# Twelve short fills after the first normalised x, in place of two long ones at the start of three attention stages

### What is the reference?

```python
xn = _layernorm(x)                         # queries; layer 0: keys and values too
q, k, v = xn @ Wq, kv @ Wk, kv @ Wv        # 16 heads of 16
attn = softmax(q @ k.T / sqrt(16))         # 512 x 512 per head
x = x + gate * (attn @ v) @ Wo
```

### What was edited?

The fill of the rows of ones is cut by slot and half into twelve pieces. GpSimd waits for the first normalised x (`s.xn`) before the first piece. The counts that it waits for afterwards follow.

```diff
                 nc.gpsimd.memset(a.V[:, :, :, :, DH:VW], 1.0).then_inc(s.const, 1)
                 pool.wait_ge(s.const, 1)
-                nc.gpsimd.memset(a.kr[KR:HALF], 1.0).then_inc(s.const, 1)
-                pool.wait_ge(s.const, 2)
-                nc.gpsimd.memset(a.kr[HALF + KR:P], 1.0).then_inc(s.const, 1)
-                pool.wait_ge(s.const, 3)
+                pool.wait_ge(s.xn, 1)
+                for r in range(RING):
+                    for j in range(2):
+                        rows = slice(j * HALF + KR, j * HALF + HALF)
+                        nc.gpsimd.memset(a.kr[rows, r], 1.0).then_inc(s.const, 1)
+                pool.wait_ge(s.const, 1 + 2 * RING)
                 if causal:
                     nc.gpsimd.memset(a.mask_q[:], 0.0).then_inc(s.const, 1)
-                    pool.wait_ge(s.const, 4)
+                    pool.wait_ge(s.const, 2 + 2 * RING)
                     nc.gpsimd.memset(a.mask_k[:], 0.0).then_inc(s.const, 1)
-                    pool.wait_ge(s.const, 5)
+                    pool.wait_ge(s.const, 3 + 2 * RING)
```

### What does the profiler show before the change?

One profiled execution on the slowest core, in us unless ns is written; L12 is line 12 of the kernel. 1 busy time (PEld: TensorE's weight loads), 2 busy tenths in 40 slices (PEclk: granted clock), 3 DMA queues, 4 the chain that ended last, 5 costly groups with the idle time before them and its releaser, 6 DMA issues. The chain is left out here.

```text
span 3906.9 us, 60337 instructions
## 1 busy us (share of the span) xinstructions
PE 3308.5 (85%) x21162; PEld 2128.5 (54%) x21162; DVE 2293.1 (59%) x5445; ACT 1494.9 (38%) x2154; POOL 799.8 (20%) x1085
## 2 busy tenths in 40 slices
PE   5698999799999499997599478779978999957993
PEld 5542333488888355665366244368855333336883
DVE  5889888331324657774411477745257988846234
ACT  0145777322233046663121122213414677713441
POOL 0100000011313300000366000014340000026636
PEclk9898999899999799997699799879989999968997
DMA  6173333113246172331544200023537222126776
GB/s 221 49 228 102 104 105 83 74 60 135 97 141 235 46 210 62 73 84 60 148 90 65 57 11 11 6 92 129 164 102 210 51 63 62 42 99 196 231 206 197
DMA packets 280703, 429.84 MB, mean 110 GB/s; under 512 B 45606, under 2 KB 204518, under 8 KB 279014
## 3 DMA queue, kind: packets, MB, share of 16 engines
q1 hardware_dynamic: 174806, 246.75, 22.1%
q0 software_dynamic: 38912, 92.32, 8.4%
q10 hardware_dynamic: 66704, 87.05, 6.4%
HBM read 239.21 MB, written 185.60 MB: 109 GB/s over the span
## 5 line engine op out<-in xcount | busy, mean ns | idle before, releaser
L1123 DVE TENSOR_REDUCE a_nm<-a_pR 128x1 f32<-128x512 f32 (+3 forms) x1536 | 869.9, 618 | 98.3 <-PE a_pR L952 50.4
L1074 ACT ACTIVATE a_P<-a_pST 128x1024 f32<-128x1024 f32 (+3 forms) x768 | 692.6, 916 | 329.9 <-PE a_pST L979 205.6
L952 PE MATMUL a_pR<-a_kl,a_ql 64*128 64x512 bf16 (+3 forms) x1536 | 545.5, 371 | 28.3 <-PEq L537 19.9
L973 PE MATMUL a_pST<-a_ql,a_kl 64*128 64x512 bf16 (+3 forms) x1536 | 425.1, 358 | 1.7 <-ACT a_P L1074 1.3
L979 PE MATMUL a_pST<-a_qr,a_kr 35*128 35x512 bf16 (+3 forms) x1536 | 419.0, 355 | 0.0
L952 PEld LDWEIGHTS a_pR<-a_kl,a_ql 64*128 64x128 bf16 x1536 | 144.4, 94 | 432.6 <-DVE a_nm L1123 245.2
L1020 PE MATMUL a_pO<-a_P,a_V 128*17 128x512 f32 (+3 forms) x3072 | 363.5, 545 | 1.4 <-ACT a_P L1074 1.3
L918 POOL CAST a_mm<-a_nm 128x16 bf16<-128x16 f32 x96 | 20.2, 211 | 1349.1 <-issue 942.9
L2662 PE MATMUL m0s_pY<-m0s_W,m0s_hT 128*128 x768 | 177.2, 385 | 0.2 <-issue 0.2
L979 PEld LDWEIGHTS a_pST<-a_qr,a_kr 35*128 35x128 bf16 x1536 | 142.5, 96 | 57.9 <-issue 1.8
L2121 PE MATMUL m3s_pH<-m3s_W,m3s_xTs 128*128 x704 | 172.1, 388 | 2.0 <-issue 1.9
(11 more groups left out here) (542 smaller groups left out, 6716.5 us busy)
## 6 DMA issues: line engine op xcount, KB each, us to landing
a_ql<-a_dq SPq DMA_DIRECT2D x192, 128.0 KB, 3.1
m0s_rows<-expert_rows SPq DMA_DIRECT2D x48, 512.0 KB, 4.1
m3s_rows<-expert_rows SPq DMA_DIRECT2D x88, 256.0 KB, 3.4
expert_y<-m3s_ysb ACTq DMA_DIRECT2D x88, 256.0 KB, 3.6
a_dq<-a_qp SPq DMA_DIRECT2D x72, 256.0 KB, 4.5
a_dk<-a_kp SPq DMA_DIRECT2D x72, 256.0 KB, 2.8
a_kl<-a_dk SPq DMA_DIRECT2D x96, 128.0 KB, 3.3
a_kl<-a_dk SPq DMA_DIRECT2D x192, 64.0 KB, 3.2
```

What stands on the lines that cost most here:

```text
L952: last = nc.tensor.matmul(o[:, 0:keys], a.ql[own_rows(j), slot, j // 2, t * P:(t + 1) * P], a.kl[own_rows(j), slot, j // 2, 0:keys], start ...
L973: nc.tensor.matmul(pST[:, pair, j, lo:S], a.kl[own_rows(j), n % RING, pair, kt * P:(kt + 1) * P], a.ql[own_rows(j), n % RING, pair, lo:S], ...
L1074: nc.scalar.activation(Pb[:, k % 2, 2 * pair:2 * pair + 2, lo:S], pST[:, pair, :, lo:S], ACT.Exp, scale=float(DH) ** -0.5).then_inc(s.exp, 1)
L1123: nc.vector.tensor_reduce(nm[:, step % 2, t, j:j + 1], bank(unit)[:, 0:keys], AX.X, ALU.max, negate=True).then_inc(s.used_dve, 1)
```

### How fast was the old version?

| | before |
|---|---|
| time, median of 3 | 3913.43 us |
| the profiled execution | 3908.63 us |
| its span | 3906.9 us |
| PE busy | 3308.5 us (85%) |
| DVE busy | 2293.1 us (59%) |
| ACT busy | 1494.9 us (38%) |
| POOL busy | 799.8 us (20%) |
| fills of `a.kr`, in each of 3 stages | 2, of 5.21 us each |
| first x normalised (start) | 169.9, 1350.3 and 2916.6 us |
| first transpose of it on PE (start) | 171.5, 1351.9 and 2918.2 us |

### What happened to the run time?

Run time went down by 0.61%.

The kernel after takes 3887.89 us (median of 4 runs, 3885.93 to 3889.05) against 3913.72 us (4 runs, 3910.79 to 3918.06): a ratio of 0.9939, with a 95% interval of 0.9927 to 0.9951, or 19 to 29 us less. The profiled execution took 3887.45 us, with a span of 3885.7 us. Run again beside the experiments, the change took 3893.9 us against 3913.14 us, a ratio of 0.9954 (0.9937 to 0.9970), which is 19.2 us less.

The account below looks back on a forecast made before the run. The prediction took a chain heading each of three projecting stages as the bound: batch 0's statistics, first normalised x, first transpose. 7 + 7.6 + 7.6 = 22 us from 3913.4 gave 3891 us, range 3883 to 3902.

Parts of the forecast that it names:

- What goes from the chain: 9.1 us a stage: Before the first transpose of each projecting stage: VectorE's small TENSOR_SCALARs lose their waits on two fills, about 4.3 + 4.85 us.
- Narrow scalar operations: VectorE's statistics of batch 0: its narrow scalar operations stood still through each GpSimd fill of 5.21 us.
- The 28 statistics are not held up: After the first normalised x: the pieces run beside 28 BATCH_NORM_STATS2 (9.23 us), which fills have not held up.
- What the pieces cost later: 1.5 us, twice: Second statistics: twelve 0.95 us pieces outlive the 28 by about 2.2 us; 1.5 us deducted in each of two stages.
- The strongest way to the other side: Second statistics: pieces alternate with some twenty VectorE operations, 0.95 us each, plus TensorE's clock: 3915 us; same 0.06, slower 0.01.
- The first stage is capped by its weights at 7 us: First stage: TensorE's first transpose waits for the last weight, landing at 164.2 us against 171.4: at most 7 us gained.
- 7.6 us in each of the other two: Causal and biased projecting stages: each gains 9.1 us less 1.5 us for the pieces.
- All of it lies ahead of work that only shifts: Whole kernel: the 22 us gain falls before later work, which only moves earlier.

### Why was the prediction right, and which of its steps were off?

The prediction was 3891 us with a gain of 22 us. Measured were 3887.89 us, 25.8 us less than the kernel before, and 3893.9 us at a second time, 19.2 us less. The mechanism was right; that the total came within 3 us is in part luck, since two series of the same pair differ by 6.6 us in the gain and the sum left out effects of 1 to 2 us that are named below. The main cause of the gain is that two GpSimd fills of 5.21 us no longer run beside the small TENSOR_SCALARs that VectorE needs before its first normalised x, in each of three stages. In the kernel before these operations took 4.47 and 5.02 us; after the change they take 0.17 us, and the three projecting blocks (the code that makes queries, keys and values) together take 368.9 us in place of 391.5 us.

- **What goes from the chain: 9.1 us a stage.** Right. The first normalisation begins 5.09 us after the stage's first statistics, in place of 14.13 us, 9.0 us less in the first stage and in the biased one. In the causal stage it is 9.7 us less, since GpSimd's work on the masks too had stood beside this chain, which the prediction did not count. That the fills are the cause is shown in both directions: with one fill done twice, the next TENSOR_SCALAR took 5.24 us in place of 0.17, the first transposes came 14.8 us later in sum, and the kernel took 3934.56 us in place of 3913.14; with the two fills left whole and only moved behind the first normalised x, it took 3890.73 us.
- **"Narrow scalar operations" are held.** Mis-stated: width is not what matters. With the twelve pieces at the old place, the four normalising TENSOR_SCALARs of 128x256 took 3.84 us in place of 1.38, while TENSOR_TENSORs of 128x4 took 0.16 us beside the same pieces. What is held is the form with one tensor in and one out with a scalar. Operations with two tensors in run on beside fills, and so do the statistics. The Trainium skill, in SBUF — State Buffer, section Who interferes with whom, states that a VectorE operation in a mode that uses both its ports excludes GpSimd and is excluded by it for a whole instruction, and that a VectorE operation with two inputs in SBUF contends with a GpSimd instruction that reads SBUF and not with one that only writes it. The traces here agree on what is held and until when: the waits end with a fill (4.47 us, 5.02 us), and TENSOR_TENSOR passed a fill, which reads nothing, in 0.16 us. The kernel before also shows the other side, in the causal stage, where GpSimd's mask selection reads the mask: the same TENSOR_TENSOR took 0.17 us beside a fill and 0.29 us beside a selection, and ended with it. No run shows in which mode the held operations ran; the normalising ones begin 0.32 us apart for 256 elements, the statistics 0.33 us. Four rows of the timeline of the kernel before, causal stage:

```profile
1347.61 0.17 DVE L58 TENSOR_TENSOR a_tmp<-a_rstd 128x4 f32<-128x4 f32 x1
1347.61 0.42 POOL L567 MEMSET a_mask_k<- 128x384 bf16 x1
1348.19 0.29 POOL L571 TENSOR_SCALAR_AFFINE_SELECT a_mask_q<-a_mask_q 128x128 bf16<-128x128 bf16 x1 [0.16 <-POOL a_mask_k L567]
1348.20 0.29 DVE L58 TENSOR_TENSOR a_tmp<-a_rstd 128x4 f32<-128x4 f32 x1
```

- **The 28 statistics are not held up.** Right, on thin ground: in the kernel before only the four statistics of batch 0 (1.41 us) stood beside a fill, and the 28 did not. Beside the pieces the 28 took 9.23 us, as before.
- **What the pieces cost later: 1.5 us, twice.** The size was right and the sum in front of it slightly off. A piece takes 0.94 us, as estimated, but the next one starts only 1.00 us after it, so that the twelve last 11.93 us and not 11.4, and outlive the statistics by 2.9 us and not 2.2. VectorE waits three times, 1.6 us together. The strongest way to the other side, pieces and VectorE's operations in turns with 0.95 us a time, did occur, but only four of the some twenty operations are of the held form, and two of these, which are issued together, share one wait. In the first stage the wait cost nothing: with whole fills it was 0.8 us in place of 1.6 us, and the block took the same 144.06 us.
- **The first stage is capped by its weights at 7 us.** Right. Its first transpose began at 163.86 us, released by the last weight, where 164.2 us was forecast (the two terms that were given, an issue at 160.5 us and 3.5 us to landing, make 164.0 us); measured from the start of the stage it came 7.2 us earlier, and the block is 7.1 us shorter, though VectorE's first normalised x came 9.0 us earlier.
- **7.6 us in each of the other two.** Nearly right: 7.8 us in each, and 7.0 and 5.9 us at the second time. The prediction did not look at the weights there, and this was a gap: in the biased stage the transpose also waited for the last weight and came only 7.1 us earlier. It cost nothing, since there VectorE's second statistics set the pace: TensorE idled another 2.57 us before its second transposes for the second normalised x, which came 7.6 us earlier. In the causal stage the first transpose came 9.7 us earlier and the second normalisation 8.1 us, but part went back to TensorE's clock: the second transposes and the value products after them ran at a granted clock of 0.76, where it was 1.00 before, and took 1.97 and 4.12 us in place of 1.09 and 3.62 us. The prediction named the clock only in its strongest way to the other side and gave it no term in the sum.
- **All of it lies ahead of work that only shifts.** Right, as far as the noise lets it be seen: the rest of the kernel took 3515.4 us before, and 3516.8 and 3522.5 us after in two executions.

The cut into twelve pieces, by contrast, shows no part in the gain once the fills are moved: with whole fills, moved, the kernel took 3890.73 us, with pieces, moved, 3893.9 us in the same series, and the three blocks took 370.6 and 371.6 us. With the cut alone, and the pieces at the old place, it took 3899.26 us; by the blocks' lengths that is 12.4 of the 19.9 us that the change gave in the same series.

### What carries over to other kernels?

When a tiny VectorE operation shows microseconds, look at what GpSimd runs at its end: here each held operation ended with a fill, and GpSimd work that nothing waits for had held up the chain that everything waited for. Put such work beside VectorE operations of a form that is not held (statistics, operations with two tensors), and leave it whole if it fits there. Cut it only if it must run beside operations that are held: each of those then waits for the piece that is running, and not for a whole fill. Then ask what ends the wait next: here it was the last weight, which in the first stage kept 2 of the 9 us.

### What did the runs show of the hardware?

- GpSimd's back-to-back fills do not keep VectorE out for the series: a TENSOR_SCALAR got in at each boundary. With whole fills one such wait came with each fill (4.47, 5.02 and, with a third fill, 5.24 us); with pieces a held operation got in each 1.00 us. A trio issued together (lines 74 to 76) passed in one gap.
- A fill of 32 x 1,024 bf16 takes 1.00 us from one to the next, one of 32 x 6,144 takes 5.26 us: the cut made the filling 1.4 us longer in all (11.93 us against 10.5).
- A TENSOR_TENSOR of 128x4 took 0.17 us beside a fill and 0.29 us beside a mask selection of GpSimd, which reads its input.
- The products behind TensorE's first transpose of a stage do not take the same time in each kernel, and the length of the idle time before it does not order them. In the first stage the first eight query products took 3.60 us after 11.66 us and after 18.90 us of idle time, 4.41 us after 13.61 us (cut alone) and 4.66 us after 23.96 us (one fill more). With one fill more in each stage the first transposes came 14.8 us later in sum, and the kernel lost 21 us.
